# A decoder layer's cross-attention: weighting in runs of four key tiles, projections dealt out anew, the bound one step later

## The diff under test

Weighting runs over four tiles instead of two, at t = 1, 5 and 9, and probs has six buffers instead of four. The pieces between the tiles are dealt out anew: transposes of batch b+2 at t = 0, 2, 4 (always in bank 0 of psA), value projections of batch b+1 at t = 1, 3, 5 (always in bank 1), key projections of batch b+2 at t = 6, 8, 10 by turns in both. The bound of batch b+1 is computed at t = 0 of step b; before, that of batch b+2 was computed at t = 8 of step b. The register of the branch is loaded at t = 6 instead of 8. The tiles hn, hT and qcol_i now lie inside stack.

```diff
-        probs = sb("probs", [KP, 4, G * GQ])
+        probs = sb("probs", [KP, 6, G * GQ])
...
-        FLAG_AT = 8
+        FLAG_AT = 6
+
+        TURNED, VALUED, KEYED = {0: 0, 2: 1, 4: 2}, {1: 0, 3: 1, 5: 2}, {6: 0, 8: 1, 10: 2}
...
             def piece(s, t):
...
-                j = t % NJ
-                if t < NJ and s.has(2):
+                if t in TURNED and s.has(2):
+                    j = TURNED[t]
 
                     if j == 0:
                         pe.wait_ge(ctx_ld[s.u], 32 * (s.half(2) + 1))
                         at_least(pe, klo_ev, NJ * (b + 2))
-                        at_least(pe, v_ev, NJ * (b + 1))
-                    if j == 2:
-                        pe.wait_ge(ctxT_ev, NJ * (b + 2) + 1)
+                    else:
+                        pe.wait_ge(ctxT_ev, NJ * (b + 2) + j)
                     for n in range(TPB):
-                        last = nc.tensor.transpose(psA[:, j % 2, n * KP:(n + 1) * KP], cin[:, s.u, TPB * j + n, :],
+                        last = nc.tensor.transpose(psA[:, 0, n * KP:(n + 1) * KP], cin[:, s.u, TPB * j + n, :],
                                                    ident[0:KP, 0:KP])
                     last.then_inc(tr_done, 1)
...
+                elif t in VALUED and s.has(1):
+                    j = VALUED[t]
+
+                    if j == 0:
+                        at_least(pe, klo_ev, NJ * (b + 2))
+                        at_least(pe, v_ev, NJ * (b + 1))
+                    else:
+                        pe.wait_ge(v_ev, NJ * (b + 1) + j)
+                    for n in range(TPB):
+                        k0 = (TPB * j + n) * KP
+                        last = nc.tensor.matmul(psA[0:KP, 1, n * D:(n + 1) * D], ctxT[:, s.par(1), k0:k0 + KP],
+                                                wvT[:, :], start=True, stop=True)
+                    last.then_inc(vp_done, 1)
+                elif t in KEYED and s.has(2):
+                    j = KEYED[t]
+
+                    if j == 0:
+                        pe.wait_ge(ctxT_ev, NJ * (b + 3))
+                    if j == 1:
+                        at_least(pe, v_ev, NJ * (b + 2))
                     if j == 2:
                         pe.wait_ge(klo_ev, NJ * (b + 2) + 1)
-                    nc.tensor.matmul(psA[:, (j + 1) % 2, 0:JW], wkT[:, :], ctxT[:, s.u, j * JW:(j + 1) * JW],
+                    nc.tensor.matmul(psA[:, j % 2, 0:JW], wkT[:, :], ctxT[:, s.u, j * JW:(j + 1) * JW],
                                      start=True, stop=True).then_inc(kp_done, 1)
...
-            def weigh_two(s, k, t):
-
-                weigh(s, k, t)
-                weigh(s, k, t + 1)
+            def weigh_run(s, k, t):
+
+                for n in range(4):
+                    weigh(s, k, t + n)
...
+            def bound(s):
+
+                pe.wait_ge(qk_ready, s.b + 2)
+                if s.has(0):
+                    pe.wait_ge(nmax_ready, s.b + 1)
+                if s in steps[3:5]:
+                    pe.wait_ge(tern_ev, steps.index(s) - 1)
+                nc.tensor.matmul(psM[0:1, 0:H], qk_max[:, :], head_cols[:, :], start=True,
+                                 stop=True).then_inc(bound_done, 1)
...
                     piece(s, t)
+                    if t == 0 and s.has(1):
+                        bound(s)
...
                     if t == 1 and s.has(-1):
-                        weigh_two(s, -1, KT - 2)
-                    elif t > 1 and t % 2 and s.has(0):
-                        weigh_two(s, 0, t - 3)
+                        weigh_run(s, -1, KT - 4)
+                    elif t > 1 and t % 4 == 1 and s.has(0):
+                        weigh_run(s, 0, t - 5)
...
                     if t == 0 and s.has(1) and s is not steps[1]:
                         mask_of(s)
+                    if t == 0 and s.has(1):
+                        judged(s)
                     if t == 1 and s.has(-1):
                         sums(s)
                     if t == SOME_AT + 1 and s.has(1):
                         queries(s)
-                    if NJ <= t < 2 * NJ and s.has(2):
+                    if t in KEYED and s.has(2):
+                        j = KEYED[t]
...
-                    if 2 * NJ <= t < 3 * NJ and s.has(1):
-                        if t == FLAG_AT:
+                    if t in VALUED and s.has(1):
+                        j = VALUED[t]
+                        if j == NJ - 1:
```

More of the change, by code:

```diff
@@ L129, in decoder_layer @@
         bv_w = sb("bv_w", [D, 2, TOK])
-        qcol_i = sb("qcol_i", [128, G, 2, S], I32)
         qrow = sb("qrow", [128, 1])
@@ L206, in decoder_layer @@
             "p (n f) -> p n f", f=F)
-        hn = sb("hn", [TOK, 2, F])
-        hT = sb("hT", [D, 2, FC, TOK])
+        flat = stack[:, :, :].rearrange("p a n -> p (a n)")
+        h0, h1, h2 = 2 * NP * F, 2 * NP * F + 4 * F, 2 * NP * F + 4 * F + 4 * FC * TOK
+        hn = flat[0:TOK, h0:h1].bitcast(F32).rearrange("p (k f) -> p k f", k=2)
+        hT = flat[:, h1:h2].bitcast(F32).rearrange("p (k c n) -> p k c n", k=2, c=FC)
+        qcol_i = flat[:, h2:h2 + 4 * G * S].bitcast(I32).rearrange("p (g h q) -> p g h q", g=G, h=2)
         psS = ps("psS", [128, 4, 512])
@@ L531, in step @@
                 for t in range(KT):
-                    if s is FIRST and t == 5:
+                    if s is FIRST and t == 4:
                         std(4, NP // 2, NP)
@@ L544, in step @@
                         act.wait_ge(sc_done, KT * b + t + 1)
-                        at_least(act, pv_done, KT * b + t - 3)
+                        at_least(act, pv_done, KT * b + t - 5)
                         nc.scalar.activation(
-                            probs[:, t % 4, :].rearrange("p (h n) -> p h n", h=2),
+                            probs[:, t % 6, :].rearrange("p (h n) -> p h n", h=2),
                             psS[0:KP, 2 * (t % 2):2 * (t % 2) + 2, 0:G * GQ // 2], ACT.Exp).then_inc(exp_done, 1)
-                    if s.has(2) and t < NJ:
-                        j = t
+                    if s.has(2) and t in TURNED:
+                        j = TURNED[t]
                         act.wait_ge(tr_done, NJ * (b + 2) + j + 1)
                         at_least(act, vp_done, NJ * (b + 1))
-                        nc.scalar.copy(ctxT[:, s.u, j * JW:(j + 1) * JW], psA[:, j % 2, 0:JW]).then_inc(ctxT_ev, 1)
-                    elif s.has(2) and t < 2 * NJ:
-                        j = t - NJ
+                        nc.scalar.copy(ctxT[:, s.u, j * JW:(j + 1) * JW], psA[:, 0, 0:JW]).then_inc(ctxT_ev, 1)
+                    elif s.has(2) and t in KEYED:
+                        j = KEYED[t]
                         act.wait_ge(kp_done, NJ * (b + 2) + j + 1)
@@ L560, in step @@
                             at_least(act, k_st[s.par(1)], 16 * (s.half(1) + 1))
-                        nc.scalar.activation(khl[:, 0, j * JW:(j + 1) * JW], psA[:, (j + 1) % 2, 0:JW], ACT.Identity,
+                        nc.scalar.activation(khl[:, 0, j * JW:(j + 1) * JW], psA[:, j % 2, 0:JW], ACT.Identity,
                                              bias=bk_c[:, :]).then_inc(khi_ev, 1)
@@ L684, in ternary @@
                 pe.wait_ge(qe_ready, s.b + 2)
+                at_least(pe, rec_c, 2 * s.b)
                 for c in range(FC):
@@ L710, in piece @@
                                                    ident[0:KP, 0:KP])
                     last.then_inc(tr_done, 1)
-                elif NJ <= t < 2 * NJ and s.has(2):
-                    pe.wait_ge(ctxT_ev, NJ * (b + 2) + min(j + 2, NJ))
+                elif t in VALUED and s.has(1):
[16 more added lines that the diff above has]
+                        at_least(pe, v_ev, NJ * (b + 2))
@@ L745, in weigh @@
                         last = nc.tensor.matmul(psV[32 * j:32 * j + 32, a * GQ:(a + 1) * GQ], vt[:, s.par(k), t, g, :],
-                                                probs[:, t % 4, g * GQ:(g + 1) * GQ],
+                                                probs[:, t % 6, g * GQ:(g + 1) * GQ],
                                                 start=(t == 0 and a == 0), stop=(t == KT - 1), skip_group_check=True)
                 last.then_inc(pv_done, 1)
-            def weigh_two(s, k, t):
-                weigh(s, k, t)
-                weigh(s, k, t + 1)
+            def weigh_run(s, k, t):
+                for n in range(4):
+                    weigh(s, k, t + n)
             def denominators(s):
@@ L783, in maxima @@
                     if s.has(2):
-                        pe.wait_ge(calm_ready, n + 2)
+                        pe.wait_ge(klo_ev, NJ * (n + 2))
+                    else:
+                        pe.wait_ge(rec_c, 2 * s.b)
+                    if s in WEIGHT_STEPS:
+                        pe.wait_ge(tern_ev, WEIGHT_STEPS.index(s) + 2)
                     pe.wait_ge(stack_ld[s.par(1)], 32 * (s.half(1) + 1))
@@ L859, in step @@
                             ffn_tokens(n)
[L860 to L870, removed]
             pe_calm = pe.alloc_register("pe_calm")
@@ L874, in _ @@
```

(15 more changed lines are left out.)

## The computation

```python
Q, K, V = proj(query, Wq, bq), proj(ctx, Wk, bk), proj(ctx, Wv, bv)   # 16 heads of 8
scores = jnp.einsum('bhqd,bhkd->bhqk', Q, K) / np.sqrt(D_K)
scores = jnp.where(mask[:, None] == 0, NEG, scores)
attn = jax.nn.softmax(scores, axis=-1)
x = jnp.einsum('bhqk,bhkd->bhqd', attn, V)
```

## Baseline

| what | value |
|---|---|
| profiled execution | 755.78 us, span 753.7 us |
| TensorE matmul busy | 700.8 us (93%) |
| VectorE busy | 551.5 us (73%) |
| ScalarE busy | 515.7 us (68%) |
| share of the chain that ended last | PE 84%, DVE 6%, ACT 4% |
| 130 to 640 us, PE busy | 506.30 of 510.00 us |
| 130 to 640 us, granted TensorE clock and DMA share | 1.00 and 0.85 |
| one exponential (L546, ACT) | 920 ns |
| high part of a key piece (L561, ACT) | 677 ns |
| one operation of the sums (L1182, DVE) | 334 ns |
| one weighting matmul (L745, PE) | 263 ns |

### Its profile

How to read it: one execution, slowest core, us unless ns; L and a number is a source line. 1 busy time by engine, 2 the same in 40 slices (tenths; PEclk the granted TensorE clock), 3 DMA queues, 4 the chain that set the end, 5 groups by cost and what they waited for, 6 DMA issues and landing times.

```text
span 753.7 us, 28515 instructions
## 1 busy us (share of the span) xinstructions
PE 700.8 (93%) x11278; PEld 544.7 (72%) x11279; DVE 551.5 (73%) x1204; ACT 515.7 (68%) x734; POOL 219.4 (29%) x278
## 2 busy tenths in 40 slices
PE   3786789999999999999999999999999999998777
PEld 1563477777777777777777778777777777786456
DVE  6777688877777777777777777777777777763653
ACT  1343457777777777777777777777777777767687
POOL 4111333333333333333333333333333333330000
PEclk9876899999999999999999999999999999999999
DMA  7202887788888888888888888888888888750001
GB/s 153 51 0 75 195 185 170 175 174 191 193 193 196 190 195 191 196 190 193 193 193 192 194 191 195 190 192 186 197 188 194 186 195 196 168 138 9 1 13 37
DMA packets 106725, 119.81 MB, mean 159 GB/s; under 512 B 31264, under 2 KB 84288, under 8 KB 106688
## 3 DMA queue, kind: packets, MB, share of 16 engines
q1 hardware_dynamic: 106688, 119.29, 70.6%
HBM read 90.11 MB, written 29.16 MB: 158 GB/s over the span
## 4 chain that ended last, share of the span: by engine, by line
PE 84%; DVE 6%; ACT 4%; issue 2%; DMA 2%; POOL 1%; SPq 0%; DVEq 0%; ACTq 0%; POOLq 0%
PE psS L818 22%; PE psV L745 22%; PE psA L731 11%; PE psA L717 11%; PE psA L709 6%; PE psM L845 2%; ACT hT L582 2%; PE psM L772 1%; PE psS L885 1%; PE psS L911 1%; PE psM L765 1%; DMA qhl_scratch<-qhl 1%; DMA bo_r<-in_L_xattn_bo_dram 1%; DVE qe L1238 1%; DVE stat L1331 1%
## 5 line engine op out<-in xcount | busy, mean ns | idle before, releaser
L546 ACT ACTIVATE probs<-psS 125x896 f32<-125x896 f32 x384 | 349.1, 920 | 163.3 <-PE psS L818 160.8
L467 POOL COPY stack<-mb 57x750 int32<-57x750 int32 x256 | 202.8, 847 | 396.6 <-DVE mb L1227 371.1
L818 PE MATMUL psS<-qs,stack 121*128 121x112 bf16 x3072 | 212.2, 214 | 5.4 <-ACT probs L546 2.6
L818 PEld LDWEIGHTS psS<-qs,stack 121*128 121x128 bf16 x3072 | 167.5, 98 | 41.3 <-issue 33.1
L745 PE MATMUL psV<-probs,vt 125*32 125x112 f32 x6144 | 188.8, 263 | 1.4 <-issue 1.2
L745 PEld LDWEIGHTS psV<-probs,vt 125*32 125x32 f32 x6144 | 141.7, 110 | 61.5 <-issue 38.5
L731 PE MATMUL psA<-wvT,ctxT 128*125 128x128 f32 x768 | 105.7, 280 | 1.1 <-DVE vt L1279 0.5
L717 PE MATMUL psA<-ctxT,wkT 128*128 128x500 f32 x192 | 102.3, 616 | 3.8 <-DVE khl L1268 3.4
L731 PEld LDWEIGHTS psA<-wvT,ctxT 128*125 128x125 f32 x768 | 91.5, 188 | 2.5 <-DVE khl L1268 1.4
L1215 DVE TENSOR_SCALAR_CACHE_REDUCE m<-mask_in 57x1500 bf16<-57x1500 int32 x32 | 54.8, 1712 | 39.8 <-issue 39.7
L1279 DVE COPY vt<-psA 125x512 f32<-125x512 f32 x96 | 63.2, 685 | 16.4 <-PE psA L731 15.8
(11 more groups left out here) (196 smaller groups left out, 550.1 us busy)
## 6 DMA issues: line engine op xcount, KB each, us to landing
stack<-khl_scratch SPq DMA_DIRECT2D x64, 750.0 KB, 9.7
khl_scratch<-khl SPq DMA_DIRECT2D x32, 750.0 KB, 3.7
cin<-in_ctx_dram SPq DMA_DIRECT2D x32, 672.0 KB
mask_in<-in_mask_BxSxS_ik_dram SPq DMA_DIRECT2D x32, 281.2 KB
qhl_scratch<-qhl SPq DMA_DIRECT2D x32, 112.0 KB, 7.1
qs<-qhl_scratch SPq DMA_DIRECT2D x64, 56.0 KB, 2.0
cin<-in_ctx_dram SPq DMA_DIRECT2D x32, 78.0 KB
mask_in<-in_mask_BxSxS_ik_dram SPq DMA_DIRECT2D x32, 46.9 KB
```

Of the source, the lines that this page charges most:

```text
L467: nc.gpsimd.tensor_copy(stack[CROW:ROWS, s.par(1), g * S2:(g + 1) * S2].bitcast(I32), mb[CROW:ROWS, :].bitcast(I32)).then_inc(rep_done, 1)
L546: nc.scalar.activation(probs[:, t % 4, :].rearrange("p (h n) -> p h n", h=2), psS[0:KP, 2 * (t % 2):2 * (t % 2) + 2, 0:G * GQ // 2], ACT.E ...
L818: last = nc.tensor.matmul(psS[:, 2 * (t % 2) + g // 4, (g % 4) * GQ:(g % 4 + 1) * GQ], keys_of(s.u, g, t), qs[0:ROWS, s.u, g, :], start=Tr ...
```

## Measured

The edit cost 13.0% of the run time.

The changed kernel takes 858.74 us (median of 4 runs, 852.96 to 864.15) against 760.01 us before: a ratio of 1.1301, with a 95% interval of 1.1194 to 1.1407. The profiled execution took 864.15 us with a span of 862.1 us, against 755.78 and 753.7 us before. It was the slowest of the four.

The account below looks back on a forecast made before the run. The prediction took TensorE to bound the steady loop at 18.99 us per step. 19.0 - 0.8 + 3.5 gave near 21.5 us, +70 us over about 29 steps, taken as 62: 823 us, range 785 to 850.

Parts of the forecast that it names:

- A step of about 21.5 us after the change: Steady loop, mask to mask: a step was forecast to go from 18.99 us to near 21.5 us.
- 19.0 - 0.8 + 3.5: Steady step: 19.0 us before, less 0.8 for saved weighting entries, plus 3.5 for added waits on VectorE.
- The wait before the third value projection: TensorE at tile 5 waits for VectorE's second copy: about 5.3 us against 4.0 of work, a stall of 1.3 us.
- One stall of 1.5 us: Before the bound at tile 0, TensorE waits for the last key projection to pass ScalarE and VectorE: about 1.5 us.
- Mask and verdict push the sums back by a further 0.7 us: On VectorE, mask and verdict follow the largest products and delay the sums by about 0.7 us.
- Three entries into the weighting saved, 0.8 us per step: TensorE enters and leaves the weighting three times fewer, at about 0.17 plus 0.1 us each: 0.8 us per step.
- If the waits are hidden, the saved entries remain and give 740 us: Rival: the queue hides VectorE's operations better than counted, saving 29 x 0.8 us, 740 us; chance of faster 0.08.
- The waits are added one by one: Stalls of 1.3 and 1.5 us and the 0.7 us push of the sums enter the step as 3.5 us.
- over about 29 steps +70 us; I take 62, since some overlap may be missed: Whole kernel: the longer steps add 70 us over about 29 steps, taken as 62 us.
- the discount: Whole kernel: the added 70 us lowered to 62 us, since some overlap may be missed.

## Afterwards

### Why the prediction was right in its direction and wrong in its size

The forecast was slower, 823 us with a range of 785 to 850; measured were 858.74 us, outside it.

**The main cause: a loop through VectorE's program order sets the step.** With the value projections dealt to tiles 1, 3 and 5, the key projections to 6, 8 and 10 and the bound to the next step, the work of one step must go in series: third value projection, weighting, key projections, an exponential and the high part on ScalarE, then on VectorE the low part, largest products, mask, verdict, sums, first copy, all of the queries and the second copy, which releases the next third value projection. VectorE's part is 11.33 us of a 21.59 us round in the trace. An undisturbed step went from 19.02 to 21.52 us, 72 us over 29 steps. Two runs show it. Moving the copies ahead of sums and queries, with every instruction kept, brought the kernel to 817.25 us. Adding one more pair of products to VectorE, 1.48 us, raised the wait of TensorE from 1.41 to 2.92 us and the kernel to 930.33 us, although VectorE was idle for a third of the span. The copies are not all of it: with them moved, the step is 20.28 us on average, still 1.26 us above 19.02, with 1.5 us of waits at its head. Of the 99 us between the two medians, some 70 come with the new dealing of the pieces and the bound and 29 with the runs of four: with the weighting alone put back to runs of two the kernel took 829.68 us.

The steps of the prediction:

- *A step of about 21.5 us after the change.* It is 21.52 us where nothing else disturbs it; that it is so near is in part luck. The terms as written, 19.0 - 0.8 + 3.5, make 21.7 us, and they miss in both directions, as the next points show. The wait before the third value projection was forecast at 1.3 us and is 1.05 to 1.41 us, but both sides of that difference were about 0.5 us short: from the end of the weighting VectorE takes 5.8 us to the end of the second copy (5.3 forecast), and TensorE has 4.5 us of work (4.0). (The 5.3 us add up to 5.2 as listed, and the time read as the end of the largest products, 413.36, is the start of the operation behind them; they end at 413.45.) One stall of 1.5 us was forecast before the bound; there are two, 0.54 to 0.76 us before the transposes and 0.71 to 0.77 us before the bound. The forecast had counted the transposes as work that covers the stall; they wait themselves, for the low part of the last key piece.
- *Mask and verdict push the sums back by a further 0.7 us.* Too much: the sums start 0.53 us after the scores that follow the weighting, against 0.14 us before, so 0.4 us later. TensorE feels 0.2 us of it before the second value projection, which starts at 423.80, 0.59 us after its scores' start at 423.21, where 0.40 is usual; the rest is already in the wait before the third one.
- *Three entries into the weighting saved, 0.8 us per step.* Slightly too much: one run of 64 matmuls takes 1.68 us to the next operation, two of 32 take 1.80 us and one more entry of 0.1 us (in the kernel before, four transposes are followed by a weighting run after 0.54 us and by scores after 0.44), so 0.22 us per merged pair, 0.66 per step.
- *If the waits are hidden, the saved entries remain and give 740 us.* Wrong. The runs of four alone, in the kernel before, took 788.06 us: the tiles that lose their weighting no longer cover VectorE and ScalarE (0.63 and 0.61 us of new waits per step). In the new order runs of two gave 829.68 us against 858.74: with runs of four, eight tiles instead of six lie on TensorE's leg of the loop, which is 10.26 us instead of 9.59.
- *The waits are added one by one.* The sum came out, but that is not how they work. With the waits at the head removed, 1.5 us, the step stayed at 21.50 us: the time came back as waits ahead of the broadcast of the mask flag and the second value projection. They are places where one loop shows, and only work taken out of the loop shortens it. Where that was done, with the copies ahead of sums and queries, the step fell by 1.24 us.
- *"over about 29 steps +70 us; I take 62, since some overlap may be missed".* This is the step that failed. The rows gave 2.5 us per step, 72 us in 29, the discount had no row behind it, and two terms were put at nothing that both made the kernel slower. Without the discount the forecast would have been 834 us, still inside the range; the two missing terms took it out:
  - the clock. After the waits at the head the granted clock fell in 9 of 23 steps of the middle, each of them 23.0 instead of 21.5 us: 0.58 us per step on average, about 17 us if all 29 are like these. With those waits moved elsewhere an undisturbed step was as long, the clock was 0.99 instead of 0.97, and the kernel took 846.15 us, 12.6 us less.
  - the entry of the loop. The first two steps took 13.8 us longer (53.63 against 39.85), with one wait of 8.2 us of TensorE for the load of the queries. It comes with the new dealing: every run that has it shows this wait, 7.7 to 9.7 us, and the runs of four alone in the kernel before do not. In the trace the load is issued only when the queries' own store has landed, 10.9 us of waiting against 3.7 before, and that store now goes out right behind a batch of large loads; that those loads delayed it was not tested.

72, 17 and 14 us make 103 of the 108.4 us between the two profiled spans; the stretch from the start of the last mask to the end is 5.0 us longer (93.5 against 88.5), which no run takes apart.

### What to carry to other kernels

Where an engine works in program order, draw the loop that a step closes through it, engine by engine, and add its legs. Where that sum is more than any one engine has to do, it is the step, however idle the engines look, and a wait moved off one place comes back at the next. A batch of work that is made longer to save entries also leaves other slots empty, so ask what those slots covered. And price the clock: a kernel that kept TensorE busy can lose more than the waits themselves once waits appear, here 1.5 us in nine of 23 steps.

### What the runs showed of the hardware that was not expected

The granted clock fell after waits that were not long. In the kernel before, TensorE was busy for 506.30 of the 510 us from 130 to 640 us, and the clock was 1.00. In the changed kernel two waits of 0.54 and 0.71 us, one shortly after the other, were followed by a stretch at the lower level, 1.2 GHz: eight value matmuls took 2.03 us instead of 1.10, and the 6 us around them (438 to 444) had a mean of 0.75 of 2.4 GHz. One step earlier, waits of 0.76 and 0.77 us in the same places were followed by full speed; what decides between the two was not tested. With 1.41, 0.67 and 0.32 us spread over the step the mean was 0.99; where it did fall there, in three steps to a mean of 0.92, it cost nothing, as the slower work only filled the wait of 1.4 us behind it. Behind a wait of 2.92 us the weighting took 3.19 instead of 1.74 us. The Trainium skill, TensorE: Matmul & The Clock Gate, section A second HAM failure mode: psum-queue depth-cycling, tells of a kernel in which frequent brief idling between groups of matmuls made the clock go back and forth between its two levels; this trace agrees, with the lower level in 9 of 23 steps. The same page of the Trainium skill, section Architectural detail: the array is 16× 32×32, not 1× 128×128, has the queue of VectorE as strictly first in, first out; the trace agrees: the second copy started at 427.06, right behind the queries, though its value projection had started at 423.80 and takes 1.1 us.

A weighting run has a fixed cost: 0.90 us for 32 matmuls in the kernel before and 1.68 us for 64 in the kernel after, to the start of the next scores, make 0.024 us for a matmul and 0.12 us for leaving it.
